# A ternary feed-forward: three token blocks, convolution from PSUM, quantisation by GpSimd and ScalarE

## The diff under test

The feed-forward becomes one block of 24 units, three token blocks (768, 768, 512) by eight feature tiles. The first quantisation's values are multiplied out for each token and split into two float16 parts, both transposed and both multiplied by w1, so PSUM holds the true hidden value but for a factor folded into the convolution's weights. Centre tap (ScalarE) and side taps (VectorE) read PSUM with one more column on either side. Each unit's SiLU is transposed and reduced by VectorE to a peak for each token and tile; after eight units the block's peaks are combined and spread. Then GpSimd multiplies, ScalarE adds and subtracts the rounding constant, and TensorE makes the outputs, while later units run. Stores go out by two tiles. The old body of `feed_forward` and the new semaphores are left out below.

```diff
-        quantiser = Levels(nc, x_sb, stats, meanvar, rstd, std, wmean, sb(whole, "levels", [P, TILES, D], BF16),
-                           {name: sb(whole, name, [P, TILES]) for name in ("peak", "raw_peak", "quant", "inverse", "dequant")}, sem, v_steps)
+        quantiser = Levels(nc, x_sb, stats, meanvar, rstd, std, wmean, [sb(whole, f"level_parts{i}", [P, TILES, D], FP16) for i in range(2)],
+                           {name: sb(whole, name, [P, TILES]) for name in ("peak", "raw_peak", "quant", "inverse", "dequant", "step")}, sem, v_steps)
...
+        v_steps.then(nc.vector.tensor_scalar(self.rows["step"][:, part], self.rows["peak"][:, part], LEVEL_GAIN / QMAX, None, ALU.mult))
...
     def finish(self, pool, block, normed):
+        nc, step = self.nc, self.rows["step"]
+        tiles = slice(block * QT, (block + 1) * QT)
         for i in range(QT):
             t = block * QT + i
             pool.wait_ge(self.rounded, t + 1)
-            self.nc.gpsimd.tensor_scalar(self.levels[:, t, :], normed[:, i, :], 1.0, -ROUND, ALU.mult, ALU.add).then_inc(self.levels_ready, 1)
+            nc.gpsimd.tensor_scalar(normed[:, i, :], normed[:, i, :], -ROUND, step[:, t:t + 1], ALU.add, ALU.mult).then_inc(self.values_ready, 1)
+        pool.wait_ge(self.values_ready, tiles.stop)
+        high, low = self.parts
+        nc.gpsimd.tensor_copy(high[:, tiles, :], normed[:, 0:QT, :]).then_inc(self.high_ready, 1)
+        pool.wait_ge(self.high_ready, block + 1)
+        nc.gpsimd.tensor_tensor(low[:, tiles, :], normed[:, 0:QT, :], high[:, tiles, :], ALU.subtract).then_inc(self.levels_ready, 1)
...
+BLOCKS = ((0, 6 * P), (6 * P, 12 * P), (12 * P, T))
+NB = len(BLOCKS)
+WIDEST = max(b - a for a, b in BLOCKS)
+UNIT_COUNT = NB * FT
+def feed_forward(nc, x_sb, out, ident, ident_h, w1q, w2q, cw_sb, cb_sb, quantiser, preload, sb, ps, sem, v_steps):
+        act_out = sb(st, "act_out", [P, FT, T])
+        xT = [sb(st, f"xT{part}", [P, CH, T + 2], FP16) for part in range(2)]
+        normed = sb(st, "normed5", [P, PER, D])
+        cw_scaled = sb(st, "cw_scaled", [P, FT * 3])
+        NCONV = 3
+        conv = [sb(st, f"conv{i}", [P, WIDEST]) for i in range(NCONV)]
+        part_peak = [sb(st, f"part_peak{i}", [P, WIDEST // P, FT]) for i in range(2)]
+        spread = sb(st, "spread", [P, WIDEST // P, P])
+        quant_bc = [sb(st, f"quant_bc{i}", [P, WIDEST]) for i in range(2)]
+        levels2 = sb(st, "levels2", [P, FT, T], BF16)
+        h_ps = [ps(st, f"h_ps{i}", [P, 2 * BANK]) for i in range(2)]
+        t_ps = ps(st, "t_ps", [P, 2 * BANK])
+        y_ps = [ps(st, f"y_ps{i}", [P, BANK]) for i in range(2)]
+        quant, dequant, raw_peak = quantiser.quant, quantiser.dequant, quantiser.raw_peak
...
+        def cut(i):
+            b, f = divmod(i, FT)
+            a, e = BLOCKS[b]
+            return b, f, a, e
+        def lt_bank(n):
+            bank = (t_ps[:, 0:BANK], t_ps[:, BANK:2 * BANK], y_ps[0][:], y_ps[1][:])[n]
+            return bank.bitcast(FP16)
+        def lt_target(half, n):
+            return xT[n // CH][:, n % CH, 1 + half * HALF * P:1 + (half + 1) * HALF * P]
+        @block.tensor
+        def _(pe):
+            def levels_up(half):
+                if half:
+                    pe.wait_ge(lt_copied, 4)
+                pe.wait_ge(quantiser.levels_ready, QB * (half + 1) // 2)
+                for n in range(4):
+                    for t in range(HALF):
+                        last = nc.tensor.transpose(lt_bank(n)[:, t * P:(t + 1) * P],
+                                                   quantiser.parts[n // CH][:, half * HALF + t, n % CH * P:(n % CH + 1) * P], ident_h[:])
+                    last.then_inc(lt_full, 1)
+            def hidden(i):
+                b, f, a, e = cut(i)
+                pe.wait_ge(lt_copied, 4 if b == 0 else 8)
+                if i >= 2:
+                    pe.wait_ge(centre_done, i - 1)
+                    pe.wait_ge(conv_done, i - 1)
+                n = e - a + 2
+                for lo in range(0, n, BANK):
+                    hi = min(lo + BANK, n)
                     for c in range(CH):
+                        for part in range(2):
+                            last = nc.tensor.matmul(h_ps[i % 2][:, lo:hi], w1q[:, c, f * P:(f + 1) * P], xT[part][:, c, a + lo:a + hi],
+                                                    start=c == 0 and part == 0, stop=c == CH - 1 and part == 1)
+                last.then_inc(h_full, 1)
+            def peaks_up(i):
+                b, f, a, e = cut(i)
+                pe.wait_ge(silu_done, i + 1)
+                if i:
+                    pe.wait_ge(part_done, i)
                 else:
+                    pe.wait_ge(lt_copied, 8)
+                if i > FT:
+                    pe.wait_ge(quant_copied, (i - 1) // FT)
+                for t in range((e - a) // P):
+                    last = nc.tensor.transpose(t_ps[:, t * P:(t + 1) * P], act_out[:, f, a + t * P:a + (t + 1) * P], ident[:])
+                last.then_inc(peaks_full, 1)
+            def quants_up(b):
+                a, e = BLOCKS[b]
+                pe.wait_ge(spread_ready, b + 1)
+                pe.wait_ge(part_done, min(FT * (b + 1) + 1, UNIT_COUNT))
+                for t in range((e - a) // P):
+                    last = nc.tensor.transpose(t_ps[:, t * P:(t + 1) * P], spread[:, t, :], ident[:])
+                last.then_inc(quant_full, 1)
+            def outputs(b, pair):
+                n = BLOCKS[b][0] // (2 * P) + pair
+                pe.wait_ge(levels2_ready, FT * (b + 1))
+                if n >= 2:
+                    pe.wait_ge(y_read, 2 * (n - 1))
+                for t in range(2):
+                    tile = 2 * n + t
+                    for f in range(FT):
+                        last = nc.tensor.matmul(y_ps[n % 2][:, t * D:(t + 1) * D], levels2[:, f, tile * P:(tile + 1) * P], w2q[:, f, :],
+                                                start=f == 0, stop=f == FT - 1)
+                last.then_inc(y_full, 1)
+            pe.wait_ge(edges, 2)
+            levels_up(0)
+            hidden(0)
+            hidden(1)
+            for i in range(UNIT_COUNT + FT + 10):
+                if i == 2:
+                    levels_up(1)
+                if 0 <= i - 2 < UNIT_COUNT:
+                    peaks_up(i - 2)
+                b, k = divmod(i - FT, FT)
+                if 0 <= b < NB and k == 2:
+                    quants_up(b)
+                b, k = divmod(i - 2 * FT - 5, FT)
+                if 0 <= b < NB and 2 * k * P < BLOCKS[b][1] - BLOCKS[b][0]:
+                    outputs(b, k)
+                if i + 2 < UNIT_COUNT:
+                    hidden(i + 2)
+        @block.scalar
+        def _(act):
+            def copy_levels(half, n):
+                act.wait_ge(lt_full, 4 * half + n + 1)
+                nc.scalar.activation(lt_target(half, n), lt_bank(n), ACT.Copy).then_inc(lt_copied, 1)
+            def centre(i):
+                b, f, a, e = cut(i)
+                act.wait_ge(h_full, i + 1)
+                if i >= NCONV:
+                    act.wait_ge(silu_done, i - NCONV + 1)
+                nc.scalar.activation(conv[i % NCONV][:, 0:e - a], h_ps[i % 2][:, 1:1 + e - a], ACT.Identity, bias=cb_sb[:, f:f + 1],
+                                     scale=cw_scaled[:, 3 * f + 1:3 * f + 2]).then_inc(centre_done, 1)
+            def silu(i):
+                b, f, a, e = cut(i)
+                act.wait_ge(conv_done, i + 1)
+                nc.scalar.activation(act_out[:, f, a:e], conv[i % NCONV][:, 0:e - a], ACT.Silu).then_inc(silu_done, 1)
+            def copy_quants(b):
+                a, e = BLOCKS[b]
+                act.wait_ge(quant_full, b + 1)
+                if b >= 2:
+                    act.wait_ge(scaled, FT * (b - 1))
+                nc.scalar.activation(quant_bc[b % 2][:, 0:e - a], t_ps[:, 0:e - a], ACT.Copy).then_inc(quant_copied, 1)
+            def add_round(j):
+                b, f, a, e = cut(j)
+                act.wait_ge(scaled, j + 1)
+                nc.scalar.activation(act_out[:, f, a:e], act_out[:, f, a:e], ACT.Copy, bias=ROUND).then_inc(rounded, 1)
+            def minus_round(j):
+                b, f, a, e = cut(j)
+                act.wait_ge(rounded, j + 1)
+                nc.scalar.activation(levels2[:, f, a:e], act_out[:, f, a:e], ACT.Copy, bias=-ROUND).then_inc(levels2_ready, 1)
+            copy_levels(0, 0)
+            copy_levels(0, 2)
+            quantiser.roots(act, last_tiles, 2)
+            preload(ACT.Silu)
+            act.wait_ge(cw_ready, 1)
+            for i in range(UNIT_COUNT + FT + 10):
+                if i < UNIT_COUNT:
+                    centre(i)
+                if i == 2:
+                    copy_levels(1, 0)
+                    copy_levels(1, 2)
+                if 1 <= i <= UNIT_COUNT:
+                    silu(i - 1)
+                b, k = divmod(i - FT, FT)
+                if 0 <= b < NB and k == 3:
+                    copy_quants(b)
```

(126 more changed lines are left out.)

272 lines of the change are left out of this document (removed).

## What the kernel has to compute

```python
def act_quant(x):
    scale = 127.0 / jnp.clip(jnp.max(jnp.abs(x), axis=-1, keepdims=True), 1e-05)
    return jnp.clip(jnp.round(x * scale), -128, 127) / scale
def weight_quant(w):
    scale = 1.0 / jnp.clip(jnp.mean(jnp.abs(w)), 1e-05)
    return jnp.clip(jnp.round(w * scale), -1, 1) / scale
def bit_linear(x, w):                      # value of the straight-through form
    return jnp.einsum('bsd,hd->bsh', act_quant(x), weight_quant(w))
...
h = bit_linear(layernorm(x), w1)           # (2048, 256) -> (2048, 1024)
h = depthwise_conv1d(h.T, conv_w, conv_b).T  # 3 taps over tokens, padding 1
h = jax.nn.silu(h)
x = x + bit_linear(h, w2)                  # (2048, 1024) -> (2048, 256)
```

## Baseline

| what | value |
|---|---|
| time, median of 3 runs | 997.61 us (993.56 to 997.95) |
| the profiled execution's own time | 994.37 us |
| its span | 992.4 us |
| mean granted TensorE clock | 0.909 |
| PE busy | 833.7 us (84%) |
| DVE busy | 772.5 us (78%) |
| ACT busy | 634.3 us (64%) |
| POOL busy | 216.6 us (22%) |

### Profiler output for the unedited kernel

How to read it: one execution, slowest core, us unless ns; L and a number is a source line. 1 busy time by engine, 2 the same in 40 slices (tenths; PEclk the granted TensorE clock), 3 DMA queues, 4 the chain that set the end, 5 groups by cost and what they waited for, 6 DMA issues and landing times. The chain is left out here.

```text
span 992.4 us, 17206 instructions
## 1 busy us (share of the span) xinstructions
PE 833.7 (84%) x6800; PEld 359.4 (36%) x6802; DVE 772.5 (78%) x1356; ACT 634.3 (64%) x1116; POOL 216.6 (22%) x259
## 2 busy tenths in 40 slices
PE   5989999979668999999999999999999986631027
PEld 3646667664551223223222222222222221310025
DVE  6643223344658999999999999999999945599987
ACT  1222222220230299999999999999999998565545
POOL 1489200030030001010110101101010002257725
PEclk9999999999885599999999999999999999765558
DMA  9200000000000000000000000000000000000002
GB/s 325 75 0 1 1 1 1 1 0 1 1 0 1 1 2 2 2 2 3 2 2 2 2 2 2 2 2 2 2 2 2 2 2 2 0 0 0 0 1 86
DMA packets 8511, 13.26 MB, mean 13 GB/s; under 512 B 941, under 2 KB 6766, under 8 KB 8174
## 3 DMA queue, kind: packets, MB, share of 16 engines
q1 hardware_dynamic: 8286, 11.36, 3.3%
q10 hardware_dynamic: 144, 0.79, 0.2%
HBM read 9.92 MB, written 2.10 MB: 12 GB/s over the span
## 5 line engine op out<-in xcount | busy, mean ns | idle before, releaser
L1170 DVE TENSOR_REDUCE part_max<-m_ps 128x1 f32<-128x512 f32 x768 | 464.9, 681 | 11.2 <-PE m_ps L1254 9.0
L1144 ACT ACTIVATE xprobs<-xs_ps 128x512 f32<-128x512 f32 x805 | 429.1, 596 | 27.0 <-PE xs_ps L1278 13.5
L1289 PE MATMUL xo_ps<-xprobs,values_sb 128*32 128x256 f32 (+1 forms) x3328 | 268.4, 393 | 15.5 <-ACT outT L1125 6.8
L1254 PE MATMUL m_ps<-key_feats,q_feats 50*128 50x512 f16 x768 | 250.6, 402 | 2.3 <-ACT q_feats L1109 1.1
L1278 PE MATMUL xs_ps<-q_feats,key_feats 52*128 52x512 f16 x805 | 243.0, 386 | 0.3 <-ACT xprobs L1144 0.3
L1289 PEld LDWEIGHTS xo_ps<-xprobs,values_sb 128*32 128x32 f32 (+1 forms) x3328 | 67.5, 108 | 154.9 <-ACT xprobs L1144 131.0
L1278 PEld LDWEIGHTS xs_ps<-q_feats,key_feats 52*128 52x128 f16 x805 | 53.1, 94 | 167.2 <-ACT xprobs L1144 136.0
L454 ACT ACTIVATE probsT<-tp 128x512 f32<-128x512 f32 (+3 forms) x34 | 18.7, 550 | 110.7 <-PE tp L402 110.7
L461 DVE TENSOR_REDUCE neg_max<-s_ps 128x1 f32<-128x129 f32 (+15 forms) x16 | 20.7, 1292 | 82.4 <-PE s_ps L394 82.4
L413 PE MATMUL o_ps<-v_sb,probsT 128*128 128x256 f32 x302 | 74.6, 384 | 0.0
L1075 POOL TENSOR_TENSOR normal<-out_sb,xtotal_inv 128x256 f32<-128x256 f32 x16 | 9.9, 621 | 262.5 <-DVE xtotal_inv L1187 262.5
(11 more groups left out here) (196 smaller groups left out, 1009.6 us busy)
## 6 DMA issues: line engine op xcount, KB each, us to landing
x_sb<-x_dram SPq DMA_DIRECT2D x4, 512.0 KB, 9.3
ctx_sb<-ctx_in_dram SPq DMA_DIRECT2D x1, 1536.0 KB
out_dram<-x_sb SPq DMA_DIRECT2D x3, 512.0 KB, 3.2
cos_sb<-cos_dram SPq DMA_DIRECT2D x4, 256.0 KB, 8.9
sin_sb<-sin_dram SPq DMA_DIRECT2D x4, 256.0 KB, 8.9
w1f<-w_dram SPq DMA_DIRECT2D x1, 1024.0 KB, 10.5
w2f<-w_dram SPq DMA_DIRECT2D x1, 1024.0 KB, 11.6
q_feats<-max_rows SPq DMA_DIRECT2D x64, 2.0 KB
```

The source lines that it names most:

```text
L1144: nc.scalar.activation(probs[n % 2][0:keys, h, :], score_bank(r, k, h)[0:keys, :], ACT.Exp, scale=1.0 / GAIN).then_inc(exps_done, 1)
L1170: nc.vector.tensor_reduce(parts[:, t, h, c:c + 1], bank[:], AX.X, ALU.max).then_inc(max_read, 1)
L1254: last = nc.tensor.matmul(bank[:], q_feats[r % GROUPS][half, h // 2, t * P:(t + 1) * P], key_feats[half, pair, c * BANK:(c + 1) * BANK], s ...
L1289: last = nc.tensor.matmul(o_ps[h * 32:(h + 1) * 32, cols], values_sb[0:keys, k, g * HG + h, :], probs[n % 2][0:keys, h, cols], start=k == ...
```

## Measured

Change in run time: -3.3%.

The changed kernel takes 963.60 us (median of 4 runs, 958.88 to 964.03), the kernel before 995.59 us in the same comparison (992.27 to 997.95). The ratio is 0.967, with a 95% interval of 0.9625 to 0.9716. The profiled execution took 963.3 us, its span is 961.5 us.

The account below looks back on a forecast made before the run. With TensorE's 3.3 us a unit near VectorE's 3.0, head to 856 us, 13 steps at 3.5 plus 7 us to 909, 11 at 3.9 to 952 and a 30 us tail gave span 982, time 984; predicted 983 us, range 966 to 1003.

Parts of the forecast that it names:

- VectorE bounds the convolution, three steps of about 0.98 us for 768 columns: Convolution: a 768-column unit costs VectorE two side steps and one reduction, about 0.98 us each, 3.0 us together.
- TensorE needs 3.3 us a unit, and more at half clock, so 3.5 us a step early: Early steps: TensorE's doubled hidden products 1.9 us plus transposes 1.4 us, over 4 us at clock 0.50; 3.5 us taken.
- 3.9 us for each of the 11 late steps: Late convolution, once quantisation joins: ScalarE makes four passes (3.4 us) per unit; 11 steps at 3.9 us reach 952 us.
- A tail of 30 us that doesn't overlap: After the convolution: ScalarE's backlog 8 us, eight multiplies and two roundings 12, last 32 output products 6, residual and store 4.
- The head ends near 856 us: Start of the feed-forward: two level copies and the last normalisation, ending near 856 us.
- The way to the other side, TensorE at half clock throughout, 1003 us: Convolution: half-clock TensorE sets the step, 4.2 us early and 5 later, about 1003 us; chance of slower 0.20.

## Review

### Why the change gained twice what was predicted

The prediction was right in the direction and wrong in the size: 983 us forecast, 14.6 us less than the 997.6 us then known, and 963.6 us measured, 32 us less than before. The measured time lies below its range of 966 to 1003 us.

The words first: a unit is one feature tile of one token block, 768 or 512 columns wide. A side step is VectorE's instruction for one of the two side taps. In each of the 24 steps one unit passes the convolution; in the 11 late ones ScalarE also makes the two roundings of an earlier unit. The head is what comes ahead of the first side step, the tail what comes behind the last.

The main cause of the measured outcome is twofold, and each part was measured on its own. First, VectorE's convolution steps are no longer stretched by GpSimd. Before, their two operands lay in SBUF while GpSimd scaled hidden values in SBUF, and a step of 2048 columns took up to 6.6 us instead of 2.34 us. With GpSimd's scaling left out of the kernel before, 24.2 us went (973.05 for 997.27 us), all of it in the convolution. The changed kernel has no such multiply ahead of the convolution, and its taps read one operand from PSUM: a side step takes 1.02 us for 768 columns whether GpSimd's later multiply runs beside it or not. No run has these taps read SBUF beside GpSimd, so that it is the operand in PSUM that protects them is concluded from the two kernels' rows and not shown by itself. Second, the second quantisation and the output products run under the convolution of later token blocks: with the same instructions put behind the convolution the changed kernel took 982.42 us, 18.8 us more. The two come to 43 us, not to the 35.2 us that the feed-forward became shorter in the traces, because the second is measured from a version whose tail had grown. In the version without the overlap the stretch up to the last side step is 27.5 us shorter than before and the stretch behind it 10.6 us longer: GpSimd's multiplies take 38.3 us in a row there, where VectorE's had taken 19.3 us. The overlap then takes off another 18.3 us.

Step by step:

- *VectorE bounds the convolution, three steps of about 0.98 us for 768 columns.* Right. The instructions take 1.01, 1.02 and 0.95 us, overlap a little, and the early step is 2.84 us where I had 3.0 us for VectorE.
- *TensorE needs 3.3 us a unit, and more at half clock, so 3.5 us a step early.* This is the step that failed. I took TensorE's rates from rows of before, 229 ns a transpose at a granted clock of 0.50 and 158 ns for 256 columns at 0.72, and used them as if they were full speed. In the changed kernel the clock stayed at 1.00 from 870 to 890 us, and there six transposes and the eight hidden products together took TensorE 2.1 us. It stood idle for 0.72 us or more in each of these steps, waiting for VectorE's side step. TensorE had room: with half its hidden products left out the kernel took 965.48 us, the same. So VectorE's 2.84 us set the early step, and not my 3.5 us. The 13 early steps with the second level copies and the first peaks took 42.5 us for 53 forecast.
- *3.9 us for each of the 11 late steps.* Also too much. Part of it is the same price of TensorE, part is arithmetic: eight of these units belong to the last block and have 512 columns, and I costed all of them with 768. ScalarE's four passes, two of 512 columns for the new unit and two of 768 for the roundings of an earlier one, follow each other in 2.65 us, not 3.4; where all four have 768 columns they take 3.08 us. Measured: 32.2 us for 43 forecast.
- *A tail of 30 us that doesn't overlap.* Right in kind, 25.6 us. The last multiplies began 6.5 us after the last side step for 8 forecast, the eight of them took 9.9 us for 11.2, and the last 32 output products took 3.68 us, at a granted clock of 1.00, for 6.
- *The head ends near 856 us.* It ended at 861.2 us. 4.4 us of that were there before the feed-forward began, in stages that the change doesn't touch: the profiled executions of all versions reach the feed-forward between 839.7 and 845.5 us, and this one was among the late ones. Another 1.6 us are the change's own: GpSimd's extra work, the split of the third quarter's levels into two parts, held up the last attention residual, which began 1.7 us after its operands were ready where before it took 0.1 us. The rest of my head was 0.8 us too long.
- *The way to the other side, TensorE at half clock throughout, 1003 us.* It did not happen. Where the clock dipped once the convolution ran, TensorE had waited for VectorE's scales (0.83 from 890 to 900 us) or for ScalarE's last roundings (0.66 from 940 to 950 us). The first dip did reach the path once: from 895 to 899 us the clock was 0.57, eight hidden products took 2.35 us instead of 1.46, and VectorE waited 2.45 us for the transposes behind them.

The errors add up: 10.5 us early, 10.8 us late and 4.4 us in the tail less than forecast, 5.2 us more in the head, 20.5 us in all between the 982 us of span forecast and 961.5 us.

The chain view of the changed kernel shows which engine sets which step (start us, us, what):

```profile
874.16 0.94 DVE conv L1564
875.12 1.02 DVE conv L1566
876.14 0.86 DVE part_peak L1571
877.00 0.94 DVE conv L1564
...
914.69 0.52 ACT act_out L1503
915.22 0.73 ACT act_out L1515
915.95 0.38 ACT levels L1520
916.32 0.25 issue
916.58 0.78 ACT conv L1497
```

Early it is VectorE alone, 2.84 us from one step to the next; once the roundings have joined it is mostly ScalarE's four passes, 2.65 us from one step to the next.

### What to carry to other kernels

A busy time can hold a wait: before pricing an engine by its rows, look whether the same instruction has two durations (2.35 and 6.5 us here), and what ran beside the long one. TensorE's durations are only worth something with the granted clock of their stretch; here the rate changed with the change itself (a transpose took 0.229 us at a granted clock of 0.50 and 0.11 us at 1.00). And a slower engine's pass (GpSimd's multiply, 1.82 us where VectorE takes 0.95) can pay under another stage, as long as the full engine's instructions there are not held up by it: 16 of the 24 multiplies given back to VectorE made the kernel 9.9 us slower, and the whole quantisation behind the convolution 18.8 us.

### What the runs showed of the hardware

- GpSimd's multiply of 768 float32 columns takes 1.82 us beside VectorE's side steps that read PSUM, and 1.81 us without them; one of 512 columns takes 1.27 us without them. The Trainium skill, "GPSIMD Engine Reference", section "Elementwise — side-by-side cycle accounting", gives 4497 ns for an addition of 2048 columns and 2293 ns for VectorE; one multiply of 2048 columns in the kernel before took 4.57 us, and VectorE's running maximum, where nothing held it, 2.28 us, which agrees.
- VectorE copied 1024 float16 columns from PSUM in 0.70 us, ScalarE in 1.03 us.
- Half of TensorE's hidden products could be left out and the granted clock was still 1.00 from 870 to 890 us (TensorE busy for 5.6 and 6.2 of 10 us); from 910 to 930 us it was 0.71 and 0.67.
- VectorE's small scalings with one SBUF operand took 1.52 and 1.85 us while GpSimd multiplied in SBUF, and 0.17 and 0.23 us while it was idle. A side step with one operand in PSUM took 1.02 us in either case.
